# The first mixture of experts: each float32 matmul replaced by four float32r matmuls of high and low parts

## The diff under test

Every operand of the first mixture is split into a high part, a copy rounded to float32r, and a low part, the operand less its high part, float32r too. A float32 matmul becomes four float32r matmuls: low by low, low by high, high by low, high by high, added in PSUM. ScalarE makes the high parts and VectorE the low parts: of the weights (8 pieces an expert), of the rows (`xTe`, `xTl`) and of the hidden units (`hTe`, `hTl`; their product is first written to `h32`). Low parts of the first expert's gate and pre-activation weights are made between `dve_ids` and the work on the gates, and those of its first 384 rows behind `gate_marks`. The split weights have one set of buffers, the unsplit ones two of 1 MB for single pieces. `xTe` and the guesses of the search no longer share memory, and some tensors of SBUF change their order.

```diff
+        sgt = after_low[:, 0:CAP].rearrange("p (s q) -> p s q", s=2)
+        h32 = after_low[:, CAP:2 * CAP].rearrange("p (s q) -> p s q", s=2)
+        assert home["xT"] == home["xn"] + 4096
+        xTl = over("xTl", [P, KC, CAP], home["xn"] + 2048)
+        pairs_w = over("pairs_w", [P, 2, 2, KC, F], home["wide"] + 4 * 2 * KC * F)
+        posts_w = over("posts_w", [P, 2, F // P, D], home["xr"])
...
-        f_w = [sig(f"f_w{s}", 48) for s in range(2)]
+        f_w = [sig(f"f_w{s}", 16) for s in range(2)]
+        f_wh = a_p2.followed(NP, 8)
+        f_wl = a_r.followed(NP, 8)
+        f_tl = a_qk.followed(NP, 3)
+        f_hh = a_v.followed(NP, 16)
+        f_hl = a_xn.followed(NP, 16)
...
             dve_ids(v, c, 0, kept_gates)
+            for piece in range(4):
+                weights_low(v, 0, 0, 0, piece)
             c(v.tensor_tensor(Wt[:], Wt[:], bc(tk[:, 1, :]), ALU.mult))
             c(v.tensor_tensor(picks, Wt[:].unsqueeze(1).to_broadcast([P, 2, NT, E]), oh_all[:], ALU.mult))
             c(v.tensor_reduce(gw_all[:], picks, AX.X, ALU.add))
             split_gates(v, c)
-            dve_gates(v, c)
+            dve_gates(v, c, lambda: first_rows_low(v))
 
...
-        def dve_gates(v, c):
+        def dve_gates(v, c, meanwhile=None):
             for n in range(3):
                 ins = v.tensor_tensor(gate_marks[:, :, n, :], hi_hot, chunks(gate3[:, n, :, :]), ALU.mult)
-            dve_sum(v, ins)
+            ins.then_inc(r_rhs, 1)
+            RS[0] += 1
+            if meanwhile:
+                meanwhile()
+            v.wait_ge(r_sum, RS[0])
...
+                sp.wait_ge(f_wl.sem, f_wl.upto(e - 1, 4) if i == 0 else f_wl.upto(e - 1) if i == 1 else f_wl.upto(e, 2))
+            src = w[("L0_ffn_gate_weight", "L0_ffn_ff_pre_act_weight", "L0_ffn_ff_post_act_weight")[i]]
+            sp.dma_start(piece_in(n).rearrange("p (k n) -> p k n", n=(F, F, D)[i]),
+                         src[bass.ds(e, 1), :, :].rearrange("e (k p) n -> p (e k) n", p=P)).then_inc(f_w[n % 2].sem, 16)
...
             def hidden(e, s, first=False):
-                pe.wait_ge(f_w[s].sem, f_w[s].upto(e // 2))
-                pe.wait_ge(f_te.sem, f_te.upto(e, 2) if first else f_te.upto(e))
+                pe.wait_ge(f_wl.sem, f_wl.upto(e, 4))
+                pe.wait_ge(f_tl.sem, f_tl.upto(e, 2) if first else f_tl.upto(e))
                 for q in range(16):
                     if first and q == 1:
                         pe_gates(pe, SEARCHED + 5)
                         turn(e, s, FIRST, 5)
                     if first and q == 8:
-                        pe.wait_ge(f_te.sem, f_te.upto(e))
+                        pe.wait_ge(f_tl.sem, f_tl.upto(e))
                     hf, f = q // 8, q % 8
...
                         pe.wait_ge(f_ye.sem, f_ye.upto(e - 1))
-                    for n, wt in enumerate((gate_w(s), pre_w(s))):
+                    for n in range(2):
                         for k in range(KC):
-                            ins = pe.matmul(ps[:, 3 + 2 * (q % 2) + n, 0:HC], wt[:, k, f * P:f * P + P],
-                                            xTe[:, k, hf * HC:hf * HC + HC], start=(k == 0), stop=(k == KC - 1))
+                            for a, rows in ((1, xTl), (1, xTe), (0, xTl), (0, xTe)):
+                                ins = pe.matmul(ps[:, 3 + 2 * (q % 2) + n, 0:HC], pairs_w[:, n, a, k, f * P:f * P + P],
+                                                rows[:, k, hf * HC:hf * HC + HC], start=(k == 0 and a == 1 and rows is xTl),
+                                                stop=(k == KC - 1 and a == 0 and rows is xTe))
                     ins.then_inc(f_h.sem, 1)
 
             def output(e, s, r):
-                pe.wait_ge(f_m.sem, f_m.upto(e, 16 if r else 8))
+                pe.wait_ge(f_hl.sem, f_hl.upto(e, 16 if r else 8))
+                if r == 0:
+                    pe.wait_ge(f_wl.sem, f_wl.upto(e))
                 pe.wait_ge(f_ye.sem, f_ye.upto(e, r - 1))
                 for g in range(F // P):
-                    ins = pe.matmul(ps[:, 7 - r % 2, 0:D], hTe[:, g, r * P:r * P + P], post_w(s)[:, g, :],
-                                    start=(g == 0), stop=(g == F // P - 1))
+                    for m, a in ((hTl, 1), (hTl, 0), (hTe, 1), (hTe, 0)):
+                        ins = pe.matmul(ps[:, 7 - r % 2, 0:D], m[:, g, r * P:r * P + P], posts_w[:, a, g, :],
+                                        start=(g == 0 and m is hTl and a == 1), stop=(g == F // P - 1 and m is hTe and a == 0))
...
+        def weights_high(act, e, j, s, piece):
+
+            i = min(piece // 2, 2)
+            n = 3 * s + i
...
+            act.wait_ge(f_w[n % 2].sem, f_w[n % 2].upto(3 * j + n // 2))
+            if piece == 0:
+                act.wait_ge(f_h.sem, f_h.upto(e - 1))
+            if piece == 4:
+                act.wait_ge(f_y.sem, f_y.upto(e - 1))
+            if i < 2:
+                ins = act.copy(pairs_w[:, i, 0, piece % 2, :], piece_in(n)[:, (piece % 2) * F:(piece % 2) * F + F])
+            else:
+                g = 2 * (piece - 4)
+                ins = act.copy(posts_w[:, 0, g:g + 2, :],
+                               piece_in(n)[:, g * D:(g + 2) * D].rearrange("p (g d) -> p g d", d=D))
+            ins.then_inc(f_wh.sem, 1)
...
+        def weights_low(v, e, j, s, piece):
+
+            i = min(piece // 2, 2)
+            n = 3 * s + i
+            v.wait_ge(f_wh.sem, f_wh.upto(e, piece + 1))
+            if i < 2:
+                k = piece % 2
+                ins = v.tensor_tensor(pairs_w[:, i, 1, k, :], piece_in(n)[:, k * F:k * F + F],
+                                      pairs_w[:, i, 0, k, :].bitcast(F32), ALU.subtract)
+            else:
+                g = 2 * (piece - 4)
+                ins = v.tensor_tensor(posts_w[:, 1, g:g + 2, :],
+                                      piece_in(n)[:, g * D:(g + 2) * D].rearrange("p (g d) -> p g d", d=D),
+                                      posts_w[:, 0, g:g + 2, :].bitcast(F32), ALU.subtract)
+            ins.then_inc(f_wl.sem, 1)
+
+        def rows_low(v, e):
+
+            for k in range(KC):
+                v.wait_ge(f_te.sem, f_te.upto(e, k + 1))
+                v.tensor_tensor(xTl[:, k, 0:512], ps[:, k, :], xTe[:, k, 0:512].bitcast(F32),
+                                ALU.subtract).then_inc(f_tl.sem, 1)
+            v.wait_ge(f_te.sem, f_te.upto(e))
+            v.tensor_tensor(xTl[:, :, 512:CAP], ps[:, 2, 0:256].rearrange("p (k q) -> p k q", k=KC),
+                            xTe[:, :, 512:CAP].bitcast(F32), ALU.subtract).then_inc(f_tl.sem, 1)
...
+        def first_rows_low(v):
+            n = FIRST * P
+            v.wait_ge(r_rhs, SEARCHED + 5)
+            for k in range(KC):
+                v.wait_ge(f_te.sem, f_te.upto(0, k + 1))
+                v.tensor_tensor(xTl[:, k, 0:n], ps[:, k, 0:n], xTe[:, k, 0:n].bitcast(F32),
+                                ALU.subtract).then_inc(f_tl.sem, 1)
+
+        def last_rows_low(v):
+            n = FIRST * P
+            v.wait_ge(f_te.sem, f_te.upto(0))
+            v.tensor_tensor(xTl[:, :, n:512], ps[:, 0:KC, n:512], xTe[:, :, n:512].bitcast(F32), ALU.subtract)
+            v.tensor_tensor(xTl[:, :, 512:CAP], ps[:, 2, 0:256].rearrange("p (k q) -> p k q", k=KC),
+                            xTe[:, :, 512:CAP].bitcast(F32), ALU.subtract).then_inc(f_tl.sem, 1)
...
+
+            def high(e, q):
+                act.wait_ge(f_m.sem, f_m.upto(e, q + 1))
+                hf, f = q // 8, q % 8
+                act.copy(hTe[:, f, hf * HC:hf * HC + HC], h32[:, q % 2, :]).then_inc(f_hh.sem, 1)
+
+            def expert(e, j, s, q0=0, last=False):
+                for q in range(q0, 16):
+                    gated(e, q)
+                    if q:
+                        high(e, q - 1)
+                    if q in (1, 3, 5, 7):
+                        weights_high(act, e, j, s, 4 + q // 2)
+                high(e, 15)
+                if not last:
+                    for piece in range(4):
+                        weights_high(act, e + 1, j + s, 1 - s, piece)
+                    turned(e + 1)
 
...
+            act.wait_ge(g_sums[0], NP * 16)
+            expert(0, 0, 0, 1)
+            expert(1, 0, 1)
+            with act.Fori(1, E // 2 - 1) as j:
                 for s in range(2):
-                    turned(2 * i + s)
-                    for q in range(16):
-                        gated(2 * i + s, q)
+                    expert(2 * j + s, j, s)
+            expert(E - 2, E // 2 - 1, 0)
+            expert(E - 1, E // 2 - 1, 1, last=True)
...
-            def expert(e, last=False):
+            def low(e, q):
+                hf, f = q // 8, q % 8
+                v.wait_ge(f_hh.sem, f_hh.upto(e, q + 1))
+                at = slice(hf * HC, hf * HC + HC)
+                v.tensor_tensor(hTl[:, f, at], h32[:, q % 2, :], hTe[:, f, at].bitcast(F32), ALU.subtract)\
+                 .then_inc(f_hl.sem, 1)
+
+            def expert(e, j, s, first=False, last=False):
```

(135 more changed lines are left out.)

## What the kernel has to compute

```python
h = x.reshape(-1, 256)
topk_probs, selected = jax.lax.top_k(softmax(h @ router_weight.T), 2)
# each expert e has 640 slots, filled by weight; xe = rows of e, (640, 256)
hidden = silu(xe @ gate_weight[e].T) * (xe @ ff_pre_act_weight[e].T)   # (640, 1024)
y = hidden @ ff_post_act_weight[e].T                                   # (640, 256)
# added to the residual rows, times the gate of the row
```

## Baseline

| | |
|---|---|
| time, median of 3 runs | 1649.3 us (1647.76 to 1652.37) |
| span of the profiled execution | 1647.2 us |
| TensorE matmul busy | 1557.5 us (95%) |
| VectorE busy | 936.8 us (57%) |
| ScalarE busy | 575.7 us (35%) |
| float32 matmuls of `hidden` (L1424) | 277.2 us |
| float32 matmuls of `output` (L1432) | 140.6 us |

### Profiler output for the unedited kernel

How to read it: one execution, slowest core, us unless ns; L and a number is a source line. 1 busy time by engine, 2 the same in 40 slices (tenths; PEclk the granted TensorE clock), 3 DMA queues, 4 the chain that set the end, 5 groups by cost and what they waited for, 6 DMA issues and landing times. The chain is left out here.

```text
span 1647.2 us, 32063 instructions
## 1 busy us (share of the span) xinstructions
PE 1557.5 (95%) x11122; PEld 1120.3 (68%) x11123; DVE 936.8 (57%) x1695; ACT 575.7 (35%) x1135; POOL 400.7 (24%) x537
## 2 busy tenths in 40 slices
PE   8999999999989839999999999999989979999996
PEld 7644444444467727777777777866667779999995
DVE  6888888888688774112111222378878664444343
ACT  4477777777655402111111111033346510000000
POOL 4000000000022103141322211256642113333331
PEclk9999999999999959999999999999999989999998
DMA  2113221111410111313432231200034136766664
GB/s 82 49 42 74 59 58 43 48 43 49 154 46 31 61 34 49 81 38 99 109 102 39 80 88 17 57 12 2 2 115 130 56 131 183 187 170 185 189 170 116
DMA packets 89081, 134.96 MB, mean 82 GB/s; under 512 B 17568, under 2 KB 66080, under 8 KB 88832
## 3 DMA queue, kind: packets, MB, share of 16 engines
q1 hardware_dynamic: 73824, 113.05, 22.0%
q0 software_dynamic: 15168, 20.72, 7.9%
HBM read 98.00 MB, written 20.84 MB: 72 GB/s over the span
## 5 line engine op out<-in xcount | busy, mean ns | idle before, releaser
L2267 DVE TENSOR_REDUCE mx<-ps 128x1 f32<-128x1024 f32 x256 | 301.0, 1215 | 47.5 <-PE ps L2411 45.2
L1424 PE MATMUL ps<-xTe,wide 128*128 128x320 f32 x1024 | 277.2, 432 | 0.1
L1424 PEld LDWEIGHTS ps<-xTe,wide 128*128 128x128 f32 x1024 | 194.4, 190 | 80.2 <-issue 0.3
L1491 DVE TENSOR_TENSOR hTe<-prT,ps 128x320 f32<-128x320 f32 x128 | 62.5, 488 | 211.9 <-ACT prT L1465 211.7
L2420 PE MATMUL ps<-QS,KS 99*128 99x512 bf16 x512 | 163.4, 380 | 0.5 <-ACT wide L2181 0.3
L2181 ACT ACTIVATE wide<-ps 128x512 f32<-128x512 f32 x256 | 137.9, 604 | 67.9 <-PE ps L2420 67.9
L2181 ACT ACTIVATE turns_of_use<-ps 128x512 f32<-128x512 f32 x256 | 135.1, 599 | 43.5 <-PE ps L2420 41.2
L2411 PE MATMUL ps<-KS,QS 96*128 96x512 bf16 x504 | 146.5, 381 | 2.1 <-DVE mx L2267 1.9
L1465 ACT ACTIVATE prT<-ps 128x320 f32<-128x320 f32 x128 | 55.9, 437 | 262.3 <-PE ps L1424 262.3
L1592 PEld LDWEIGHTS ps<-xw_all,w1t 128*128 128x128 f32 x1248 | 145.5, 192 | 2.9 <-issue 1.0
L1592 PE MATMUL ps<-xw_all,w1t 128*128 128x128 f32 x1248 | 145.9, 275 | 0.7 <-ACT xw_all L1622 0.7
(11 more groups left out here) (320 smaller groups left out, 2269.0 us busy)
## 6 DMA issues: line engine op xcount, KB each, us to landing
w1t<-in_L_ffn_w SPq DMA_DIRECT2D x39, 1024.0 KB
wide<-in_L_ffn_gate_weight SPq DMA_DIRECT2D x8, 1024.0 KB, 5.8
wide<-_L_ffn_ff_pre_act_weight SPq DMA_DIRECT2D x8, 1024.0 KB, 8.5
wide<-L_ffn_ff_post_act_weight SPq DMA_DIRECT2D x8, 1024.0 KB, 10.9
wide<-in_L_ffn_w SPq DMA_DIRECT2D x1, 8192.0 KB, 27.2
QS<-wide SPq DMA_DIRECT2D x192, 32.0 KB, 1.9
KS<-wide SPq DMA_DIRECT2D x192, 32.0 KB, 2.0
VS<-V_all SPq DMA_DIRECT2D x32, 128.0 KB, 2.1
```

The costliest lines, as they stand in the source:

```text
L1424: ins = pe.matmul(ps[:, 3 + 2 * (q % 2) + n, 0:HC], wt[:, k, f * P:f * P + P], xTe[:, k, hf * HC:hf * HC + HC], start=(k == 0), stop=(k == ...
L1491: v.tensor_tensor(hTe[:, f, hf * HC:hf * HC + HC], sgt[:, q % 2, :], ps[:, 4 + 2 * (q % 2), 0:HC], ALU.mult).then_inc(f_m.sem, 1)
L2267: v.tensor_reduce(mx[:, s, t:t + 1], ps[:, b:b + 2, :], AX.XY, ALU.max).then_inc(h_rm.sem, 1)
```

## Measured

The kernel now needs 3.0% more time.

The changed kernel takes 1699.1 us (1697.09 to 1700.11, 4 runs) against 1649.3 us: 1.0298 of the time before, 95% interval 1.0283 to 1.0312, so 49.8 us slower. The prediction was 1661 us with a range up to 1682.

The account below looks back on a forecast made before the run. The prediction took TensorE to bound the first mixture, busy 53.00 of 53.00 us in an expert's length. It added 4 us for hidden products, 4 for outputs and 4 for the start, 12 us, to reach 1661 us, range 1647 to 1682.

Parts of the forecast that it names:

- Slower: Whole kernel: the change makes it slower, chance 0.69; within 0.3% 0.2, faster by over 0.3% 0.11.
- the 12 us: Whole kernel: forecast added time, 4 us hidden products, 4 us outputs, 4 us start, giving 1661 us.
- Four passes save no columns: First mixture's matmuls: float32 already streams its columns about four times, so four float32r products save nothing.
- The price of a pass: Eight experts' matmuls: added weight changes cost 4 ns each in hidden products, 6.5 ns in outputs, 4 us apiece.
- The splitting stays off the path: Inside an expert: VectorE gains some 17 us, ScalarE about as much, both near half of 53 us; waits have 2.2 us slack.
- The start: Ahead of the first expert: added splitting counts there and moves TensorE's start by about 4 us.
- the forecast chain: Before the first expert: four low weight parts push VectorE's marks from 633.4 to about 638, two low row parts follow.
- The strongest other way of the prediction: First mixture's matmuls: excess over four cycles vanishes, 8 us back against the start's 4, giving 1645 us, not slower.
- weight loads that don't hide, or float32r columns slower than a cycle: Matmuls: loads not hidden under a 256-column pass of 107 ns, or slower float32r streaming, cost tens of us or more.

## Afterwards

### Why the prediction missed: float32r matmuls pay a fixed price each

Slower was right, and the 12 us were a quarter of the 49.8 us measured. Most of the loss, 36.0 us, is a fixed price that each float32r matmul pays. Step by step:

- **Four passes save no columns: right.** A float32 product already took 1292 cycles for 320 columns (2.153 us for a group of four at a clock of 1.00), 4.04 a column, and four float32r matmuls stream the same columns at one cycle each: with 512 columns instead of 320 in the hidden matmuls a step grew by 192 cycles. The Trainium skill, "FP8 and Floating Point Precision", section TensorE Precision Notes, describes true float32 as four passes, high and low by high and low; by these 4.04 cycles the trace agrees.
- **The price of a pass: the step that failed, and the main cause.** The prediction took what float32 records exceed their columns by, 4 ns with 320 columns and 6.5 with 256, for the price of a change of weights, and charged it for each added change: 8 us. The added price is 36.0 of the 49.8 us. The float32r matmuls take 13.3 and 10.1 ns more than their columns each (steps of 146.7 and 116.7 ns against 133.3 and 106.7), where a quarter of a float32 product lies 1.3 ns above; over 2048 and 1280 matmuls that is 24.8 + 11.2 us. With the high and low parts as bfloat16 and the same number of matmuls, loads and columns the steps fell to 135.8 and 109.2 ns and the time to 1670.1 us: the price belongs to float32r, not to the number of matmuls or of weight changes. The size was misread too: by their steps of 269.2 and 215.8 ns the float32 records exceed two passes by 2.5 ns at either width; busy time over count also takes in the end of the last record of each burst. At 2.5 ns for each added change the sum is 1024 x 2.5 + 640 x 2.5 = 4.2 us, which is what the bfloat16 steps add; the float32r price has no counterpart in the float32 records. It doesn't grow with the columns from 320 to 512 (32 cycles with either), and loading half of the weights' columns left it where it was. What in the engine takes these cycles, which of the two operands brings them, and why 256 columns pay 24, no run here shows. The Trainium skill, "TensorE: Matmul & The Clock Gate", section Back-to-back issue gap, gives N/2.4 + 2.5 ns for the gap of an isolated matmul of N columns at full clock. The bfloat16 steps of this stream, 135.8 and 109.2 ns, agree with its 135.8 and 109.2; the float32r ones don't.
- **The splitting stays off the path: right in size, wrong in one place.** For VectorE some 17 us more were forecast for each expert and about as much for ScalarE; VectorE was busy 25.35 us and ScalarE 20.26 of 58 us, against 10.41 and 8.34 of 53. But the subtraction that makes the low part of the hidden units has both inputs in SBUF, and in expert 1, the second, GpSimd makes four multiplications of 128x1024 in SBUF, 7.68 us in a row. One subtraction of 0.48 us then stood for 7.98 us, TensorE waited 5.3 us and made 13 of its next matmuls in steps of 267 ns, at the lower clock, 1.2 GHz; this is 7 us in all. The same multiplications ran before, beside VectorE's multiply with one input in PSUM, which kept its 0.49 us. With them moved to where VectorE reads PSUM the kernel took 1690.3 us, 8.8 less. The prediction counted VectorE's time and not what GpSimd does beside it. The Trainium skill, "SBUF — State Buffer", section Who interferes with whom, says that a VectorE instruction with two SBUF inputs contends with a GpSimd instruction that reads SBUF; 7.98 us beside 7.68 us agree.
- **The start, forecast 4 us, measured 5.4: near, but its chain was incomplete.** VectorE's marks ended at 638.0 us as forecast. The first rows ended later still: two weight loads of 1 MB, which the new single-piece buffers let start at 629.0 and 631.3 us, ran beside the gather. With these loads held back the first transposes came 6.6 us behind the first gather instead of 9.75, the marks ended last, and the first hidden matmul came 11.7 us behind the first gather, 4 us more than the 7.7 before: the forecast chain by itself. The time, 1698.4 us, shows no difference, as the 1.3 us gained lie within the spread of the runs.
- **Not foreseen:** a wait of 1.9 us of TensorE with no releaser in the trace, between two experts at 879 us, followed by 13 matmuls at the lower clock, 3.7 us together. It was not tried. TensorE's loop over experts returns there, and from 874 to 884 us the instruction queue makes three transfers of 16 KB, where elsewhere in the mixture one comes about every 16 us; that TensorE waited for its instructions is only a guess. The lower clock doesn't always follow it: in five of the six other kernels profiled the same wait, 1.6 to 2.1 us, was followed by steps at full clock. The kernel with GpSimd's multiplications moved is one of them, so some 2 of its 8.8 us can be this.

The sum from the spans: 36.0 for the matmuls, 7 for the stall, 3.7 for that wait and 5.4 for the start make 52.1; the stretch behind the first mixture is 2.8 us shorter than before (584.9 against 587.7 us), which leaves 49.3 of the 49.7 us between the two profiled executions. The six other kernels share the changed kernel's code in that stretch, and it took them between 584.1 and 588.3 us, so 2.8 us can be the difference of two executions.

The strongest other way of the prediction, that the excess over four cycles a column vanishes, went the wrong way round: float32's passes have almost none of it and float32r's have more. On the slow side it named weight loads that don't hide, or float32r columns slower than a cycle, at tens of us. The size came, but by neither: half the loaded columns changed no step, and a column took one cycle.

### What to carry to other kernels

Before one replaces a float32 matmul by other passes, count the streamed columns: here four passes of one cycle a column were the four cycles that float32 took, so there was nothing to gain; fewer passes were not tried. Take the step between starts in a stream, not the busy time of overlapping records, as the price of a matmul, and take it for the type that will be used. When work moves to VectorE, look at where its inputs lie and at what GpSimd reads in that stretch, besides adding up its time.

### What the runs showed of the hardware

- Steps of a stream with a new weight load for each matmul, at full clock: float32r 111.5 ns with 128 columns, 116.7 with 256, 146.7 with 320, 226.8 with 512; bfloat16 109.2 with 256 and 135.8 with 320; a float32 record, which streams twice, 215.8 with 256 and 269.2 with 320.
- A load record of float32r weights is 190 ns for 128 columns and 136 for 64, of bfloat16 98 for 128. With 256 and 320 streamed columns the difference of 54 ns changed no step.
- After a wait of 3.3 to 6.3 us for VectorE's subtraction TensorE ran at 1.2 GHz in every kernel profiled that had it; after the wait of 1.6 to 2.1 us between two experts it did so in two of seven. With 320 float32r columns 11 to 20 matmuls ran at the lower clock behind such waits; with 128 columns the steps stayed at 213 ns for 27 us behind the wait of 5.6 us and for 55 us behind one of 1.7 us (mean granted clock 0.73 from 890 to 940 us), and this ate some 40 of the 72 us that the shorter matmuls had saved.
- Two loads of 1 MB each, from another queue, lengthened the time from the first gather of 128 rows to the use of the first three gathers' rows from 6.6 to 9.75 us.
- Four GpSimd multiplications in a row, 7.68 us, held up one VectorE subtraction with both inputs in SBUF for all four, 7.98 us instead of 0.48; VectorE instructions with one input in PSUM kept their time beside the same four.
